# A decoder layer with sixteen routed experts: experts written out, bounds loaded at once, more buffers, biases by partition, statistics moved

### Which function is being tuned?

```python
x = x + attn(layernorm(x), Wq, Wk, Wv, Wo)          # 32 sequences of 128 tokens, width 256, 16 heads
x = x + xattn(layernorm(x), ctx, ctx, ...)          # 8 heads, gates, decay, causal mask, norm of each head
x = x + ffn(layernorm(x))                           # 16 experts, the best 4 of each token

def ffn(x):
    probs = softmax(x @ router_w + router_b)
    topw, topi = top_k(probs, 4)
    combine = sum_k(one_hot(topi, 16) * (topw / sum(topw)))
    for e in range(16):                             # 256 -> 512 -> 256
        acc += (gelu(x @ w1[e] + b1[e]) @ w2[e] + b2[e]) * combine[:, e]
    return acc
```

### Which lines change?

It writes all sixteen experts out. The bounds of the tiles that lie in loops (`t_inner`, without an expert's first tile) are loaded by each engine in one go before the first expert. `e_y` and `e_idx` get three sets: one for tiles followed by another of the same expert, and two, by turns, for an expert's last tile. `xt_meta` gets two buffers. SyncE loads an expert's first tile before it writes the next expert's tail, and the weights of experts 2 and 3 no longer share memory with `b2_in`. The output biases `b2` lie one expert a partition, and a 128x128 matrix `pick_r` selects a row. The mean and variance of the second layer norm are computed on VectorE and GpSimd in attention (a fifth lag), and `x_q` is issued earlier on ScalarE.

```diff
-        b2_r = sb("b2_r", [P, EXPERTS, DIM], F32R)
+        b2_in = sb("b2_in", [EXPERTS, DIM])
+        b2_r = sb("b2_r", [P, DIM], F32R)
+        pick_r = [sb(f"pick_r{u}", [P, P], F32R) for u in range(4)]
...
-        xt_meta = sb("xt_meta", [P, BLOCKS, PAY - DIM])
+        xt_meta = sb("xt_meta", [P, 2, BLOCKS, PAY - DIM])
...
-        e_y = [sb(f"e_y{k}", [P, DIM]) for k in range(BLOCKS)]
+        e_y = [[sb(f"e_y{n}{k}", [P, DIM]) for k in range(BLOCKS)] for n in range(3)]
...
+        def inner_bounds(engine):
+
+            return [0] + [engine.value_load(t_inner[0:1, e:e + 1], min_val=0, max_val=MAX_TILES - EXPERTS)
+                          for e in range(1, EXPERTS + 1)]
...
# SyncE
-            for e in range(2):
+            for e in range(4):
                 load_w(sp, e, e)
...
                 if has(i - 1):
                     sp.wait_ge(rows_meta.sem, rows_meta.at(i - 1))
-                sp.dma_start(xt_meta[:], from_[:, :, DIM:PAY]).then_inc(ld_meta.sem, 16)
+                    sp.wait_ge(ld_meta.sem, ld_meta.at(i - 1))
+                sp.dma_start(xt_meta[:, bass.ds(i % 2, 1)]..., from_[:, :, DIM:PAY]).then_inc(ld_meta.sem, 16)
...
+                load(begin + e)
+                if e < EXPERTS - 1:
+                    write_tail(e + 1)
+                if 2 <= e < EXPERTS - 4:
                     sp.wait_ge(w_lo_s.sem, w_lo_s.at(e))
-                    load_w(sp, e + 4, u)
-                with sp.If(end > first + 1):
-                    with sp.Fori(first + 1, end) as i:
-                        load(i)
+                    load_w(sp, e + 4, e % 4)
+                with sp.If(end > begin):
+                    with sp.Fori(begin, end) as j:
+                        load(j + e + 1)
...
+            inner = inner_bounds(sp)
             write_tail(0)
-            four_experts(0, False)
-            with sp.Fori(1, EXPERTS // 4 - 1) as four:
-                four_experts(four, False)
-            four_experts(EXPERTS // 4 - 1, True)
+            for w in range(4):
+                sp.wait_ge(scatter[w].sem, scatter[w].at(SEQS // 4 - 1))
+            for e in range(EXPERTS):
+                expert(e, inner[e], inner[e + 1])
...
# GpSimd, attention
+                if on(5):
+                    pool.wait_ge(q_stats.sem, q_stats.at(i - 5))
+                    pool.tensor_tensor(q_var[:], q_mv[:, :, 1], eps[:, 0:2], ALU.add)
+                    pool.tensor_tensor(q_neg[:], q_mv[:, :, 0], minus[:], ALU.mult)
+                    pool.drain()
+                    pool.tensor_tensor(q_rs[:], q_var[:], half[:, 0:2], ALU.pow)
+                    pool.drain()
+                    pool.tensor_tensor(q_rstd[:, bass.ds(2 * (i - 5), 2)], q_rs[:], plus[:], ALU.mult)
+                    pool.tensor_tensor(q_mr[:, bass.ds(2 * (i - 5), 2)], q_neg[:], q_rs[:], ALU.mult
+                                       ).then_inc(q_norm.sem, 1)
...
# VectorE, attention (behind a_xn, ahead of a_inv)
+                if on(5):
+                    dve.drain()
+                    for b in range(2):
+                        dve.bn_stats(q_stat[:, b], res[:, bass.ds(2 * (i - 5) + b, 1), :]...
+                                     ).then_inc(q_stats.sem, 1)
+                    dve.drain()
+                    for b in range(2):
+                        dve.bn_aggr(q_mv[:, b], q_stat[:, b]).then_inc(q_stats.sem, 1)
...
# VectorE, prepare and cross
-                for half_ in range(2):
-                    at = slice(half_ * EXPERTS // 2, (half_ + 1) * EXPERTS // 2)
-                    dve.tensor_tensor(b2_r[32:33, at], b2_in[:, at], b2_r[0:1, at].bitcast(F32), ALU.subtract)
+                dve.tensor_tensor(b2_r[32:32 + EXPERTS], b2_in[:], b2_r[0:EXPERTS].bitcast(F32), ALU.subtract)
...
-                if on(0):
-                    dve.bn_stats(n_stat[:, 0], seq(i))
...
# VectorE, experts
+            def evict_last(i, e, k):
+
+                dve.wait_ge(summed[k].sem, summed[k].at(i))
+                if e >= 2:
+                    dve.wait_ge(added_last[e % 2][k].sem, added_last[e % 2][k].at(e // 2 - 1))
+                evict(i, e, k, e % 2)
+
+            def evict_inner(j, e, k):
+
+                dve.wait_ge(summed[k].sem, summed[k].at(j + e))
+                dve.wait_ge(added_inner[k].sem, added_inner[k].at(j))
+                evict(j + e, e, k, 2)
...
# ScalarE: the copy of b2 moves from prepare into attention's last steps; x_q
+                if on(0):
+                    if isinstance(i, int) and i < 3:
+                        act.wait_ge(q_norm.sem, q_norm.at(0 if i < 2 else PAIRS - 1))
+                    if has(i - 1):
+                        act.wait_ge(q_t.sem, q_t.at(i - 1))
+                    act.activation(x_q[:], seq(i), ACT.Identity, bias=q_mr[:, bass.ds(i, 1)],
+                                   scale=q_rstd[:, bass.ds(i, 1)]).then_inc(ln2_q.sem, 1)
                 if on(5):
                     act.wait_ge(pick4.sem, pick4.at(i - 5))
...
-                if on(0):
-                    act.wait_ge(mean_r.sem, mean_r.at(i))
...
# ScalarE, one expert ahead
+                act.copy(pick_r[u][:], picks[:, bass.ds(e, 1)].to_broadcast([P, P])).then_inc(b1_s.sem, 1)
...
# TensorE
-                        pe.matmul(ps_y[k], ones_r[:], b2_r[:, bass.ds(e, 1)].rearrange("p a d -> p (a d)"),
-                                  start=False, stop=False)
+                        pe.matmul(ps_y[k], pick_r[u][:], b2_r[:], start=False, stop=False)
...
             pe.wait_ge(tiling.sem, tiling.at(0))
+            inner = inner_bounds(pe)
             turn(0)
```

More of the change, by code:

```diff
@@ L55 @@
 PAIRS = SEQS // 2
-NORMS = 2 + X_HEADS
+NORMS = 1 + X_HEADS
 GROUPS = X_DH + 1
@@ L64 @@
 C_SEL = C_THR + EXPERTS * TOKENS // ROWS
-C_END = C_SEL + 2 * X_HEADS
+C_PICK = C_SEL + 2 * X_HEADS
+C_END = C_PICK + EXPERTS
 HL_ROWS = 104
@@ L149, in joined @@
     attention.peeled(PAIRS + 3)
+    attention.peeled(PAIRS + 4)
     cross.head(begin=2)
@@ L238, in decoder_layer @@
         a_res = step("a_res")
-        n_stat = sb("n_stat", [P, 2, 6])
-        n_mv = sb("n_mv", [P, 2, 2])
+        n_stat = sb("n_stat", [P, 6])
+        n_mv = sb("n_mv", [P, 2])
+        q_stat = sb("q_stat", [P, 2, 6])
+        q_mv = sb("q_mv", [P, 2, 2])
+        q_var = sb("q_var", [P, 2])
+        q_rs = sb("q_rs", [P, 2])
+        q_neg = sb("q_neg", [P, 2])
+        q_rstd = sb("q_rstd", [P, SEQS])
+        q_mr = sb("q_mr", [P, SEQS])
+        minus = sb("minus", [P, 2])
+        plus = sb("plus", [P, 2])
         n_var = sb("n_var", [P, X_HEADS])
@@ L440, in decoder_layer @@
         y_out = step("y_out", BLOCKS)
-        added = [step(f"added{k}", 16) for k in range(BLOCKS)]
+        added_last = [[step(f"added_last{n}{k}", 16) for k in range(BLOCKS)] for n in range(2)]
+        added_inner = [step(f"added_inner{k}", 16) for k in range(BLOCKS)]
         x_v = x.rearrange("b t d -> t b d")
@@ L518, in cross @@
                     sp.dma_start(out_v[:, bass.ds(i - 4, 1), :], res[:, bass.ds(i - 4, 1), :]).then_inc(store.sem, 16)
+                if isinstance(i, int) and i >= SEQS + 4:
+                    e = i - SEQS - 4
+                    sp.wait_ge(w_lo_s.sem, w_lo_s.at(e))
+                    load_w(sp, e + 4, e)
             Stage(sp, SEQS, CROSS_LAGS, 2, cross).run()
@@ L539, in load_rows @@
                     sp.wait_ge(rows_meta.sem, rows_meta.at(i - 1))
-                sp.dma_start(xt_meta[:], from_[:, :, DIM:PAY]).then_inc(ld_meta.sem, 16)
-            def expert(e, u, first, end, tail_follows, refills):
-                if tail_follows:
-                    write_tail(e + 1)
+                    sp.wait_ge(ld_meta.sem, ld_meta.at(i - 1))
+                sp.dma_start(xt_meta[:, bass.ds(i % 2, 1)].rearrange("p a k n -> p (a k) n"), from_[:, :, DIM:PAY]
+                             ).then_inc(ld_meta.sem, 16)
@@ L546, in load, with expert @@
+            def expert(e, begin, end):
                 def load(i):
                     load_rows(i, e, nc.s_assert_within(
-                        (i - first) * ROWS + e * REGION, 0, EXPERTS * REGION - ROWS,
+                        (i - begin - e) * ROWS + e * REGION, 0, EXPERTS * REGION - ROWS,
                         skip_runtime_bounds_check_because="an expert's tiles lie in its region"))
-                load(first)
-                if refills:
+                load(begin + e)
+                if e < EXPERTS - 1:
+                    write_tail(e + 1)
+                if 2 <= e < EXPERTS - 4:
@@ L598, in attention @@
                     pool.memset(gw_t[:], 0.0).then_inc(cleared.sem, 1)
-            Stage(pool, PAIRS, 4, 2, attention).run()
+            Stage(pool, PAIRS, 5, 2, attention).run()
             pool.wait_ge(setup.sem, setup.at(0))
@@ L632, in add, with expert @@
                     pool.indirect_dma_start(out, bass.IndirectOffsetOnAxis(
-                        ap=e_idx[k][:], axis=0), e_y[k][:], None, compute_op=ALU.add).then_inc(added[k].sem, 16)
```

(139 more changed lines are left out.)

101 lines of the change are left out of this document (42 added, 59 removed).

### What does the profiler show before the change?

The page is one execution under the profiler, slowest core; times in us unless marked ns, Lnnn a source line. Parts: engine busy times, 40 slices in busy tenths (PEclk is TensorE's granted clock), DMA queues, the critical chain, the costliest instruction groups (busy, mean ns, idle before and its releaser), DMA issues.

```text
span 999.8 us, 26378 instructions
## 1 busy us (share of the span) xinstructions
PE 910.4 (91%) x7066; PEld 860.0 (86%) x7068; DVE 654.9 (65%) x2029; ACT 603.4 (60%) x1725; POOL 450.7 (45%) x590
## 2 busy tenths in 40 slices
PE   9999957999999999994688899979999999899995
PEld 6899947989889888882578899979999999899995
DVE  7877744788888888886255565555556565475553
ACT  4555544677766767774356566656666666475662
POOL 3211100055455555557134456554665646455665
PEclk9999978999999999995789999999999999999998
DMA  6400030133333333322676655654565655545554
GB/s 199 132 0 0 1 115 18 47 111 113 113 102 107 109 110 105 110 92 99 185 170 134 157 81 89 141 124 73 85 140 88 150 116 88 108 80 90 88 89 56
DMA packets 114707, 100.34 MB, mean 100 GB/s; under 512 B 31138, under 2 KB 106018, under 8 KB 114658
## 3 DMA queue, kind: packets, MB, share of 16 engines
q1 hardware_dynamic: 87682, 61.76, 22.0%
q0 software_dynamic: 26976, 38.03, 20.5%
HBM read 52.82 MB, written 46.92 MB: 100 GB/s over the span
## 4 chain that ended last, share of the span: by engine, by line
DMA 21%; PE 19%; issue 5%; DVE 4%; POOL 4%; DVEq 1%; SPq 1%; POOLq 1%; ACT 1%; ACTq 0%
DMA out_rows<-e_y,e_idx 19%; PE psum L1252 16%; DVE e_y L976 2%; DMA xt_rows<-routed_rows 2%; PE psum L1448 2%; POOL routed_rows L619 1%; POOL tick L631 1%; POOL out_rows L632 1%; PE psum L1474 1%; SPq L450 1%; DVE e_idx L975 0%; DVEq L975 0%; DVEq L450 0%; DMA routed_rows<-pay,r_dst 0%; ACT e_xh L1182 0%
## 5 line engine op out<-in xcount | busy, mean ns | idle before, releaser
L632 POOL DMA_INDIRECT out_rows<-e_y,e_idx x144 | 236.5, 1642 | 53.3 <-issue 48.6
L1252 PE MATMUL psum<-e_xh,w_parts 128*128 (+1 forms) x1152 | 246.9, 287 | 11.7 <-issue 7.6
L1252 PE MATMUL psum<-w_parts,e_hh 128*128 128x256 f32 x1152 | 229.5, 289 | 3.0 <-DVE e_hl L968 2.8
L1189 ACT ACTIVATE e_h<-psum,e_b 128x256 f32<-128x256 f32 x288 | 134.8, 474 | 160.7 <-PE psum L1252 128.7
L1252 PEld LDWEIGHTS psum<-e_xh,w_parts 128*128 128x128 f32 x1152 | 197.0, 193 | 14.0 <-issue 13.8
L1252 PEld LDWEIGHTS psum<-w_parts,e_hh 128*128 128x128 f32 x1152 | 178.5, 191 | 6.3 <-DVE e_hl L968 5.1
L1252 PE MATMUL psum<-e_xl,w_parts 128*128 (+1 forms) x576 | 164.8, 286 | 0.0
L1252 PE MATMUL psum<-w_parts,e_hl 128*128 128x256 f32 x576 | 162.9, 283 | 0.0
L619 POOL DMA_INDIRECT routed_rows<-pay,r_dst x128 | 126.9, 991 | 45.2 <-issue 44.6
L631 POOL TENSOR_TENSOR tick<-half 1x1 f32 (+1 forms) x144 | 47.1, 327 | 194.2 <-DVE e_y L976 147.5
L962 DVE TENSOR_TENSOR e_xl<-psum,e_xh 128x512 f32 (+1 forms) x73 | 50.4, 691 | 112.5 <-ACT e_xh L1182 108.1
(11 more groups left out here) (206 smaller groups left out, 1866.7 us busy)
## 6 DMA issues: line engine op xcount, KB each, us to landing
xt_rows<-routed_rows SPq DMA_DIRECT2D x73, 256.0 KB
w_in<-w SPq DMA_DIRECT2D x32, 512.0 KB, 5.1
routed_rows<-pad SPq DMA_DIRECT2D x16, 288.0 KB, 2.7
res<-x SPq DMA_DIRECT2D x16, 256.0 KB, 2.9
c_t<-ctx_t SPq DMA_DIRECT2D x32, 128.0 KB, 2.2
c_x<-ctx_t SPq DMA_DIRECT2D x128, 32.0 KB
out_rows<-res SPq DMA_DIRECT2D x32, 128.0 KB
xt_meta<-routed_rows SPq DMA_DIRECT2D x73, 32.0 KB
```

What stands on the lines that cost most here:

```text
L632: pool.indirect_dma_start(out, bass.IndirectOffsetOnAxis(ap=e_idx[k][:], axis=0), e_y[k][:], None, compute_op=ALU.add).then_inc(added[k].s ...
L1189: act.activation(e_h[:, m], ps_hid[m], ACT.Gelu, bias=e_b1[:, u, m:m + 1]).then_inc(hidden_s[m].sem, 1)
L1252: mm = pe.matmul(out_, a, b, start=(first and n == 0), stop=(last and n == len(todo) - 1))
```

### How long did it take before?

| | |
|---|---|
| median time | 997.18 us |
| time of the profiled execution | 1001.62 us |
| its span | 999.8 us |
| TensorE matmul busy | 910.4 us (91%) |
| VectorE busy | 654.9 us (65%) |
| ScalarE busy | 603.4 us (60%) |
| GpSimd busy | 450.7 us (45%) |
| mean granted TensorE clock | 0.954 |

### What happened to the run time?

New time over old: 0.9659, so faster.

The changed kernel takes 961.91 us, the median of three runs (961.72 to 966.23), against 997.18 us: 35.3 us less, a ratio of 0.9659 with a 95% interval of 0.9617 to 0.9701. The forecast was 972 us, 956 to 986. The profiled execution after took 961.91 us (span 960.1). That of before was 4.4 us slower than its median, so the differences between the two traces add up to 39.7 us, and up to 4.4 us of any of them can belong to that one execution.

The account below looks back on a forecast made before the run. TensorE was taken to bound nearly all of the kernel, so only its waits could be won. Gains of 7.5, 1.5, 6 and 17 us against losses of 5.5 and 1 gave -25.5, about 972 us, range 956 to 986.

Parts of the forecast that it names:

- the handover from attention to cross attention would win 9 us: Handover: biases on sixteen partitions shrink copy and subtractions to about half a microsecond, -7.5, and about -1.5 from the clock.
- cross attention would win 6 us: Cross stage: it waits 8.2 us for x_q; with statistics known from attention x_q no longer waits for them, -6.
- 17 us from the experts: Experts: loads without the group's bounds ahead, two row-weight buffers and sums not waiting for the last scatter, -17 with some clock.
- 21 us of waits for rows and for the loading of bounds: Experts: row waits of 19.1 us, 5.5 of them the first tile, and 7.6 of loading bounds; most should go.
- a third of the waits to the loading of bounds at the groups' heads: Experts: loading bounds in front of a group of four was said to cost TensorE 7.6 us.
- 5.5 us lost at the experts' start: Experts' start: sixteen bounds in a row move the first row load from 479.72 to about 485, +5.5.
- the half microsecond of the forecast: Loading of bounds: 7.6 us for three times five bounds, taken as 0.5 us a load.
- VectorE's extra work just fits into attention: Attention: VectorE gets some 1.3 us more a pair, with 1.8 idle in a pair of 7.2, so it just fits: +1.
- The 1 us that was set against it: Attention: +1 us, set against the gains for VectorE's extra work of some 1.3 us a pair.

### Why the kernel got faster, and more than forecast

The main cause is the second buffer for the experts' row weights. With that buffer taken back alone the changed kernel took 980.8 us instead of 961.9, and given to the kernel before alone it brought 997.6 to 983.9. With one buffer SyncE, which issues all these loads in order, could not go on to its next transfers until VectorE had copied the weights of the tile before. That cost in two ways:

- At an expert change the megabyte of another expert's weights went out only just ahead of the next rows. In one place of the changed kernel with one buffer the rows were issued 2.7 us behind the transposition that freed their buffer, 1.0 us behind the weights, and TensorE waited 3.46 us. With two buffers they were issued 0.8 us behind that transposition and 2.7 us behind the weights, and were there in time. Of the delay 1.9 us is the later issue; the rest, at least 1.3 us, is that the rows took longer to arrive (7.2 us from issue to use against at most 5.9). That it was the weights ahead of them that slowed them is likely but was not tried alone. The Trainium skill, DMA: Bandwidth & Descriptors, section Queues, rings and completion order, says that each DMA engine consumes descriptors in ring order. The traces agree as far as they go, with 2.8 us from issue to use for the experts' first rows, with no weights just ahead, and 7.2 for those behind the weights.
- At the heads of the second, third and fourth group in the kernel before, SyncE began to load bounds only behind that copy, so the rows went out 4.2, 6.1 and 4.9 us behind the transposition and TensorE waited 0.6, 2.3 and 1.6 us. With nothing but the second buffer added they went out 1.0, 1.6 and 1.2 us behind it, and TensorE did not wait for them.

Point by point:

- The forecast that the handover from attention to cross attention would win 9 us was right: TensorE waits 2.8 us there instead of 10.0, and the first x_q comes 9.6 us earlier, 1.1 of it won in attention. With the biases in one row again the kernel took 973.0 us, 11 more, of which its trace shows 8.3 us up to the first x_q. 4096 numbers on one partition took ScalarE 3.60 us and VectorE 4.48; spread over sixteen they take 0.40 and 0.41. The Trainium skill, VectorE: DVE Perf Modes, section Why `tensor_reduce` can't reduce along partition axis, calls each partition's lane an independent pipeline, and VectorE's two durations agree.
- The forecast that cross attention would win 6 us, since x_q no longer waits for its statistics, came near in size but not by its mechanism. That wait of 8.2 us went, but a wait of 12.0 us for VectorE's x_hl took its place. From the fourth sequence to the last the stage takes 248.75 us instead of 253.05, 4.3 less, and there TensorE's idle time rose by 2.5 us while its busy time fell by 6.8, at a mean clock of 1.00 instead of 0.99. Another 2.7 us were won between the first and the fourth. What shortened the busy time stays open, and no run took the moved statistics back alone, so that the size came out is luck as far as is known.
- The forecast of 17 us from the experts, as most of 21 us of waits for rows and for the loading of bounds with some clock, is the step that failed, in size and in what carries it. The stage became 28.9 us shorter: 18.1 us of TensorE's idle time, and 10.8 us because the same matmuls ran at a mean clock of 0.99 instead of 0.97. The forecast's total of the waits was near and the clock that hangs on them far too low, even if part of the 10.8 us, at most 4.4, belongs to the profiled execution of before, which took that much more than the median. It also gave a third of the waits to the loading of bounds at the groups' heads. With the bounds loaded in fours again the kernel took 958.5 us, not more than 961.9: the stage was 3.6 us longer and its start 5.3 us earlier. The extra sums, put back to one set, cost 10.4 us: not by late rows, as the forecast had it, but because VectorE waited for scatters ahead of the halves that TensorE needed. The second buffer for row weights, one of several parts in the forecast, was the largest.
- The forecast of 5.5 us lost at the experts' start was right: 17.4 us from the count to the first rows instead of 12.4, so 4.9 lost. Twelve loads fewer in a row gave back 5.3 us, 0.44 us a load, near the half microsecond of the forecast.
- The forecast that VectorE's extra work just fits into attention held: TensorE is busy for 50.00 of 50 us as before, beside 43.22 us of VectorE instead of 37.37, which is 0.84 us in a pair of 7.2 and not 1.3. The 1 us that was set against it did not show: attention ended 1.1 us earlier, for a reason that stays open.

The sum of the forecast, 25.5 us less, was 10 short of the measured 35.3, nearly all of it in the experts; the range, 956 to 986, held the time.

### What carries over to other kernels?

Where one engine issues all transfers in order, look at the wait that it sits in longest and ask what it could issue meanwhile: a small buffer that waits for a slow reader holds every large transfer behind it. A wait that ends just before the next transfer can start is free in the steady state and costs where something else has to be issued in between. And when TensorE's short waits are summed, the stretch at the lower clock behind them belongs to the price: here up to 10.8 us beside 18.1.

### What was unexpected of the hardware?

The clock does not follow from the length of a wait alone. In the changed kernel TensorE was busy without a gap from 105 us to 125.4, then waited 2.76 us at the handover; from 129.0 us on the granted clock was 0.50, the lower level of 1.2 GHz, and the 512-column matmuls took 0.63 us apiece, and 0.39 again from about 132.8 us on. In the experts of the kernel before, a wait of 2.50 us was followed by 2 us at 0.50. In the experts of the changed kernel a wait of 2.43 us, up to 506.27, left the clock at 1.00, and the step took 8.98 us, only 0.2 more than 6.35 and the wait.

The loads of bounds at a group's head cost TensorE 2.5 us for five in the kernel before, where the groups were a loop, and 1.1 us for four in code written out; what the loop's part in that is was not tried.
